# Last attention group and experts of a gated cross-attention block: routing in a bank of its own, weight transposes moved, hidden remainders all on VectorE

**Profile.** One profiled execution on the slowest core, in us unless ns is written; L12 is line 12 of the kernel. 1 busy time (PEld: TensorE's weight loads), 2 busy tenths in 40 slices (PEclk: granted clock), 3 DMA queues, 4 the chain that ended last, 5 costly groups with the idle time before them and its releaser, 6 DMA issues.

```text
span 419.1 us, 8916 instructions
## 1 busy us (share of the span) xinstructions
PE 378.0 (90%) x2822; PEld 346.7 (83%) x2822; DVE 289.0 (69%) x803; ACT 298.1 (71%) x962; POOL 229.0 (55%) x297
## 2 busy tenths in 40 slices
PE   7988999999999999999999999887799999999800
PEld 7977788988989989989989888676699999999800
DVE  2537676778878788788776776867756566566556
ACT  3679888887888888888897867645666666666531
POOL 5434534444774764763862643634235777777771
PEclk9999999999999999999999999995999999999975
DMA  6995000032031031030030030054501112220076
GB/s 188 227 205 152 27 0 26 3 86 58 16 107 39 11 106 38 13 100 13 13 102 14 15 113 2 20 155 141 177 1 39 50 53 60 60 63 27 23 224 200
DMA packets 48293, 31.06 MB, mean 74 GB/s; under 512 B 3037, under 2 KB 45291, under 8 KB 48256
## 3 DMA queue, kind: packets, MB, share of 16 engines
q1 hardware_dynamic: 42480, 24.82, 22.6%
q0 software_dynamic: 2304, 4.20, 2.8%
q10 hardware_dynamic: 3472, 1.58, 1.3%
HBM read 18.51 MB, written 12.62 MB: 74 GB/s over the span
## 4 chain that ended last, share of the span: by engine, by line
PE 64%; DVE 9%; SPq 8%; POOL 6%; issue 5%; DMA 4%; ACT 2%; DVEq 0%; POOLq 0%
PE pxb L831 12%; PE q L831 12%; PE yb L831 11%; PE sc L922 11%; PE sc L831 7%; PE tr L931 5%; SPq L356 4%; DVE px L1174 3%; POOL probs L521 3%; SPq L328 2%; PE sc L918 1%; DVE neg_max L1216 1%; DMA y_late<-ye,row_i 1%; PE rb L1123 1%; DMA xe<-x_slots 1%
## 5 line engine op out<-in xcount | busy, mean ns | idle before, releaser
L700 ACT ACTIVATE probs<-sc,neg_max 128x128 f32<-128x128 f32 x256 | 90.5, 366 | 31.3 <-DVE neg_max L1216 29.3
L521 POOL TENSOR_TENSOR probs<-probs,rsums 128x512 f32<-128x512 f32 x64 | 66.7, 1043 | 49.6 <-DVE rsums L1221 49.4
L922 PE MATMUL sc<-XT,q 128*128 128x128 f32 x512 | 67.6, 275 | 0.0
L831 PE MATMUL pxb<-probs_t,X 128*128 128x512 f32 x192 | 60.3, 422 | 4.0 <-DVE px L1174 3.9
L922 PEld LDWEIGHTS sc<-XT,q 128*128 128x128 f32 x512 | 62.7, 193 | 0.1
L1216 DVE TENSOR_REDUCE neg_max<-sc 128x4 f32<-128x512 f32 x64 | 44.2, 691 | 22.6 <-PE sc L922 17.3
L831 PE MATMUL q<-lat_t,A 128*128 128x256 f32 x360 | 57.0, 295 | 1.1 <-DVE lat_t L1174 0.9
L831 PE MATMUL yb<-px,Bw 128*128 128x256 f32 x384 | 55.2, 285 | 0.2 <-DVE px L1174 0.2
L1174 DVE TENSOR_TENSOR probs_t<-tr,probs_t 128x512 fp32r<-128x512 f32 x64 | 43.8, 685 | 14.6 <-ACT probs_t L708 13.9
L1395 DVE TENSOR_TENSOR hid_full<-silu,q 128x320 f32<-128x320 f32 x64 | 31.1, 487 | 32.4 <-ACT silu L796 32.4
L700 ACT ACTIVATION_READ_ACCUMULATOR probs<-sc,neg_max 128x1 f32 x256 | 52.1, 203 | 0.0
(11 more groups left out here) (191 smaller groups left out, 746.2 us busy)
## 6 DMA issues: line engine op xcount, KB each, us to landing
x_slots<-empty SPq DMA_DIRECT2D x1, 2580.0 KB, 21.3
xe<-x_slots SPq DMA_DIRECT2D x8, 322.5 KB, 3.3
y_tokens<-empty SPq DMA_DIRECT2D x1, 2048.0 KB, 26.0
ew_early<-in_L_ffn_wi_gate_dram SPq DMA_DIRECT2D x5, 256.0 KB, 2.8
ew_early<-in_L_ffn_wi_up_dram SPq DMA_DIRECT2D x5, 256.0 KB, 3.2
ew_early<-in_L_ffn_wo_dram SPq DMA_DIRECT2D x5, 256.0 KB, 3.9
tok<-in_ctx_dram SPq DMA_DIRECT2D x8, 128.0 KB
tok<-in_x_dram SPq DMA_DIRECT2D x8, 128.0 KB
```

Source lines behind the costliest of these rows:

```text
L521: pool.tensor_tensor(probs[:, i % 2], probs[:, i % 2], rsums[:, i % 2].unsqueeze(2).broadcast_to((P, PAIRS, P)), ALU.mult).then_inc(norm_d ...
L700: act.activation(probs[:, r, j], sc_bank[r][:, j * P:(j + 1) * P], ACT.Exp, bias=neg_max[:, r, j:j + 1], accum_out=sums[:, r, j:j + 1]).th ...
L831: mm = pe.matmul(o, w(a), v(b), start=start and t == 0, stop=stop and t == 2, **kw)
L922: mm = pe.matmul(s[:, j], flat(q[:, p, b, h:h + 2]), XT[:, p, b], start=False, stop=j == PAIRS - 1, skip_group_check=True)
```

**Timings so far.**

| what | us |
|---|---|
| time, median of three runs (lowest to highest) | 420.87 (420.42 to 422.75) |
| time of the profiled execution, and its span | 420.98, 419.1 |
| TensorE matmul busy | 378.0 |
| ScalarE busy | 298.1 |
| VectorE busy | 289.0 |
| GpSimd busy | 229.0 |
| busy of TensorE between 310 and 390 us | 80.0 of 80 |
| busy of TensorE between 260 and 310 us | 40.6 of 50 |
| first product of an expert starts at | 303.09 |

**Reference program.**

```
x [32, 64, 128]; 16 heads of 64; 8 experts of width 512; 2048 tokens
latents = layernorm(x)                              # inside: again with g2, b2
q       = ln(latents) @ Wq
k, v    = split([ln(ctx_1024), ln(latents)] @ Wkv)  # 128 keys in each of 32 batches
out     = softmax(mask(q k^T / 8)) v @ Wout
x1      = x + tanh(g_xattn) * out
xn      = layernorm(x1)
top-2 of 8 experts by softmax(xn @ gate_w.T)
for each choice k and expert e (at most 320 rows each):
    h = silu(rows @ wi_gate[e].T) * (rows @ wi_up[e].T)    # 512 wide
    y = h @ wo[e].T
x_out   = x1 + tanh(g_ffn) * (weighted sum of both choices' y)
```

**Patch.**

- The output projection of a group is spread over the next group's slots as two heads in each of eight (before: none, 2, 2, 2, 2, 3, 3, 2); in the last group as four heads in each of slots 0 to 3, and its own first eight heads in slot 7 (before: four there).
- The routing of the group ahead of the last uses the PSUM bank q1 in place of r, and is brought forward: its transposes come in slot 4, its norm in slots 5 and 6, its top 2 in slot 7. Three weight transposes are done in slots 1, 2 and 6 of the last group, the rest have more banks, and the last two are finished behind the first expert's input. The last product with the tokens goes to its own bank.
- The gate's logits are read by VectorE straight from PSUM, with no copy, in every group; the layer-norm statistics are taken in two slots and the mask one slot later.
- In the experts the remainders of all eight units are taken on VectorE; before, GpSimd took four and VectorE four.

```diff
...
-HEADS_OF_SLOT = {1: (0, 2), 2: (2, 4), 3: (4, 6), 4: (6, 8), 5: (8, 11), 6: (11, 14), 7: (14, 16)}
-HEADS_OF_SLOT_LAST = {1: (0, 4), 2: (4, 8), 3: (8, 11), 4: (11, 14), 5: (14, 16)}
+HEADS_OF_SLOT = {i: (2 * i, 2 * i + 2) for i in range(HALVES)}
+HEADS_OF_SLOT_LAST = {i: (4 * i, 4 * i + 4) for i in range(4)}
...
-        W_BANK = (sc_bank[0], q_bank[0], sc_bank[1], q_bank[1])
+        W_SLOTS = (1, 2, 6)
+        W_BANK = ((q_bank[0],) * 4 + (sc_bank[1], tr_bank, px_bank, sc_bank[0])
+                  + 3 * (q_bank[0], sc_bank[1], sc_bank[0], q_bank[1]) + (q_bank[0], sc_bank[1], px_bank, y_bank))
+        W_PARKED = 2
+        assert len(W_BANK) == len(W_TURNS)
+        LAST_MIX_BANK = sc_bank[0]
...
+        def mix_bank(v):
+
+            return LAST_MIX_BANK if isinstance(v, int) and v == LAST - 1 else px_bank
+
+        def chain_bank(n):
+
+            return q_bank[1] if isinstance(n, int) and n == NG - 2 else r_bank
+
+        def bank_used_by(t):
+
+            return max((a for a in range(t) if W_BANK[a] is W_BANK[t]), default=None)
...
                         ln_gain(g + 2, p)
                     if ln and i == 5:
                         ln_shift(g + 2, p)
+                    if not more and i == 5:
+                        token_rstd(g - 1)
+                        number_tokens(g - 1, 1 - p)
                     if tail and i == 5:
                         count_tokens(g - 2)
                     if tail and i == 6:
                         scatter(g - 2, p, 0)
-                    if not more and i == 6:
-                        token_rstd(g - 1)
-                        number_tokens(g - 1, 1 - p)
                     if tail and i == 7:
                         scatter(g - 2, p, 1)
                 if y and not tail:
             scatter(NG - 1, 1, 1)
             count_tokens(NG - 1)
 
-            def hidden_rest(e, f):
-
-                pool.wait_ge(hid_hi, e * UNITS + f + 1)
-                pool.tensor_tensor(hid[:, 0, 1, f], hid_full[:, f], hid[:, 0, 0, f].bitcast(F32),
-                                   ALU.subtract).then_inc(hid_lo[0], 1)
-
             def send_rows(e, p, c):
 
                 if isinstance(e, int) and e == E - 1:
 
             def expert(e, p, number):
                 first = isinstance(e, int) and e == 0
-                for f in range(FC):
-                    hidden_rest(e, f)
                 if not first:
                     if not (isinstance(e, int) and e == 1):
...
                     u = g * HALVES + i
                     if tail and i == 3:
                         copy_xnt(g - 2)
...
                         X_round(g + 1, 1 - p)
                     if tail and i == 4:
                         gate_ratio(g - 2)
-                    if y and i == (7 if more else 5):
+                    if y and i == (7 if more else 3):
                         copy_y(g - 1)
+                    if not more and i in W_SLOTS:
+                        weights_round(W_SLOTS.index(i))
...
+            probs_round(LAST - 1, 1, False)
             px_round(LAST - 2, 1, HALVES - 2)
-            probs_round(LAST - 1, 1, False)
-            weights_round(0)
-            copy_xnt(NG - 2)
+            gate_ratio(NG - 2)
+            weights_round(3)
             px_round(LAST - 1, 1, HALVES - 1)
-            weights_round(1)
-            gate_ratio(NG - 2)
+            weights_round(4)
+            weights_round(5)
             copy_y(NG - 1)
-            for t in range(2, 7):
-                weights_round(t)
+            weights_round(6)
+            weights_round(7)
             copy_xnt(NG - 1)
-            weights_round(7)
             weights_round(8)
             gate_ratio(NG - 1)
             act.activation(silu_warm[:], tanhs[:, 0:1], ACT.Silu)
-            for t in range(9, 3 * E):
+            for t in range(9, 3 * E - W_PARKED):
                 weights_round(t)
             turn_round(0, 0, 0)
             turn_round(0, 0, 1)
+            for t in range(3 * E - W_PARKED, 3 * E):
+                weights_round(t)
...
+                if mix_bank(v) is px_bank and not early:
                     pe.wait_ge(px_lo, v)
-                product(px_bank[:], lambda a: X[:, p, a, i % GB], lambda b: probs_t[:, i % 2, b], 512
+                product(mix_bank(v)[:], lambda a: X[:, p, a, i % GB], lambda b: probs_t[:, i % 2, b], 512
                         ).then_inc(px_done, 1)
...
+                if bank_used_by(t) is not None:
+                    pe.wait_ge(w_lo, bank_used_by(t) + 1)
+                if j == 0:
+                    pe.wait_ge(in_ew[e], 48)
+                for c in range(FC):
+                    mm = pe.transpose(W_BANK[t][:, c * P:(c + 1) * P], raw_weights(e)[:, j, c], ident[:])
+                mm.then_inc(w_turned, 1)
...
+                    if not more and i == 7:
+                        transpose_xn(g - 1, 1 - p)
...
-                    if not more and i == 6:
-
-                        pe.wait_ge(slot_done, g - 1)
+                    if not more and i == 4:
+
+                        pe.wait_ge(q_copied, NG * 8)
                         transpose_y(g - 1)
+                    if not more and i in W_SLOTS:
+                        turn_weights(W_SLOTS.index(i))
                     if not more and i == 7:
-                        out_heads(g, p, 0, HEADS // 4)
+                        route_logits(g - 1)
+                        out_heads(g, p, 0, HEADS // 2)
...
             mix(LAST - 2, NG - 1, 1, HALVES - 2, False)
             transpose_probs(LAST - 1, 1, False)
-            transpose_xn(NG - 2, 0)
-            turn_weights(0)
-            out_heads(NG - 1, 1, HEADS // 4, HEADS // 2)
-            mix(LAST - 1, NG - 1, 1, HALVES - 1, False)
-            turn_weights(1)
-            turn_weights(2)
-            route_logits(NG - 2)
-            out_heads(NG - 1, 1, HEADS // 2, 3 * HEADS // 4)
-            positions(NG - 2)
-            out_heads(NG - 1, 1, 3 * HEADS // 4, HEADS)
             turn_weights(3)
             turn_weights(4)
+            positions(NG - 2)
+            mix(LAST - 1, NG - 1, 1, HALVES - 1, False)
+            turn_weights(5)
+            out_heads(NG - 1, 1, HEADS // 2, HEADS)
+            turn_weights(6)
+            turn_weights(7)
+            transpose_y(NG - 1)
+            turn_weights(8)
+            transpose_xn(NG - 1, 1)
+            turn_weights(9)
+            route_logits(NG - 1)
             pe.wait_ge(slot_done, NG - 1)
-            transpose_y(NG - 1)
-            for t in range(5, 8):
-                turn_weights(t)
-            transpose_xn(NG - 1, 1)
-            route_logits(NG - 1)
-            turn_weights(8)
-            turn_weights(9)
+            turn_weights(10)
+            turn_weights(11)
             positions(NG - 1)
-            for t in range(10, 3 * E):
+            for t in range(12, 3 * E):
                 turn_weights(t)
             pe.wait_ge(slot_done, NG)
             turn(0, 0, 0, 1)
             turn(0, 0, 1, 1)
+            pe.wait_ge(w_lo, 3 * E - W_PARKED - 2)
             for _ in range(10):
-                pe.transpose(px_bank[:, 0:P], ident[:], ident[:])
+                pe.transpose(q_bank[1][:, 0:P], ident[:], ident[:])
...
+                if f == 0 and isinstance(e, int) and e == 0:
+                    pe.wait_ge(w_lo, 3 * E - W_PARKED + k + 1)
...
-                        pe.wait_ge(w_lo, 3 * E)
+                        pe.wait_ge(w_lo, 3 * E - W_PARKED)
...
+            def ln_stats_of(n, p, loads, batches):
+                dve.wait_ge(in_tok[p], loads * 48)
+                for b in batches:
+                    dve.bn_stats(stats[:, b], tok[:, p, b]).then_inc(stats_step, 1)
+
             def ln_stats(n, p, loads):
-                dve.wait_ge(in_tok[p], loads * 48)
-                for b in range(GB):
-                    dve.bn_stats(stats[:, b], tok[:, p, b]).then_inc(stats_step, 1)
+                ln_stats_of(n, p, loads, range(GB // 2, GB))
...
-            ROUTE = 6
+            ROUTE = 5
+
+            def logits(n, c):
+                return chain_bank(n)[:, c * E:(c + 1) * E]
...
-                step(dve.tensor_copy(flat(logits[:]), r_bank[:, 0:TC * E]))
                 apart(dve)
-                step(*(dve.max(top[:, c], logits[:, c]) for c in range(TC)))
+                step(*(dve.max(top[:, c], logits(n, c)) for c in range(TC)))
                 dve.tensor_tensor(gap[:], top[:, :, 1], top[:, :, 0], ALU.subtract).then_inc(gap_done, 1)
-                step(*(dve.max_index(top_i[:, c], top[:, c], logits[:, c]) for c in range(TC)))
+                step(*(dve.max_index(top_i[:, c], top[:, c], logits(n, c)) for c in range(TC)))
                 step(dve.tensor_copy(choice[:].rearrange("p (c k) -> p c k", k=TOP_K), top_i[:, :, 0:TOP_K]))
                 dve.wait_ge(counts_step, n * TC + 1)
...
                         ab_rest(4 + i)
                     if tail and i == 0:
                         residual(g - 2, p, h - 1)
```

(99 more changed lines are left out.)

5 lines of the change are left out of this document (removed).

**Predicted.** TensorE was taken as never idle between 310 and 390 us and nearly never in the attention loop. Gains of 1.0 + 1.3 + 1.5 + 0.4 for the loop = 4.2 gave 416.7 us, range 414.0 to 419.2.

**Outcome.** Run time went up by 0.52%.

The kernel became slower: 424.71 us as the median of 20 runs (422.22 to 426.15) against 422.78 us of the kernel before (20 runs, 419.42 to 424.26), a ratio of 1.0052 with a 95% interval of 1.0034 to 1.0069.

A forecast was written before the change was run, and what follows sets the result against it.

The forecast's parts named there:

- three places: Last attention group, 1.0 us; its serial routing up to the first expert's rows, 1.3 us; the tail's row stores, 1.5 us.
- The attention loop is nearly never idle, so an even spread of heads is worth some tenths: Attention loop: even head spread and logits read from PSUM each worth at most some tenths; 0.4 us counted for the loop.
- A bank of its own and the earlier slot remove the wait in the last group, 1.0 us: Last group: TensorE's 0.68 us wait for older routing and the late last normalisation both go; 1.0 us counted.
- The last group's routing chain gets 1.3 us shorter: Up to the first expert's rows: 0.97 us scatter gone, logits copy about 0.3, weight transposes out of the way; 1.3 us.
- Without its four remainders for each expert GpSimd's last row store starts 1.5 us earlier: Tail: two stores of the seventh expert go before 391.84, the last store starts at about 401.8; 1.5 us less.
- VectorE holds with all remainders: Experts: VectorE takes 4 x 0.48 us more for each, fills about 10 of 11.1 us, and should hold.
- The way to a slower kernel that I named: Experts: VectorE delays products 0.2 us on average in all 64 units, 13 us, giving about 429 us; chance of slower 0.05.

**Why the prediction was wrong.**

I forecast 416.7 us, 4.2 below, from three places; it came out 1.9 us above (424.71 against 422.78, medians of 20 runs). Of the 8.0 us between forecast and result 1.9 are in the base, since I started from 420.87, a median of three runs. The main cause is the last attention group: from its first row maximum to the copy of its y it takes 44.10 us after the change and 39.09 before, 5.0 us more, where I had counted 1.0 us less. It repeats: the two other profiles of kernels that leave this group as changed have 44.08 and 44.09. The second loss is in the first group, 2.3 us up to its end in the profile. 1.48 of them are a stretch at the low clock. The change itself adds that VectorE waits for a load a slot too early there: with the layer-norm statistics back in one slot, and the mask back, the kernel took 423.34 us, 1.4 less. A faster loop (2.73 us over the six groups in the middle) and a shorter way from the copy of y to the first product of an expert (2.4 us) hide most of the two.

- **The attention loop is nearly never idle, so an even spread of heads is worth some tenths.** Wrong by size, on the good side: the six groups in the middle went from 184.74 to 182.01 us, and with the old spread put back alone they took 183.95. Busy was read as full: TensorE was busy 39.5 us of 40 there, and the time still fell. Between the changed kernel and that one, the two heads put into slot 0 cost 0.22 us for each group and took 0.36 from slot 5, which lost one head, and 0.22 from slot 7, which lost none; slot 6, which lost one, kept its time. Why the gains fall so is not shown.
- **A bank of its own and the earlier slot remove the wait in the last group, 1.0 us.** This is the step that failed. The wait did go, but it was smaller than I read it: the 0.68 us stood on a row of weight loads, and the matmuls behind them had waited 0.24. And I looked only at what was removed; what the new places of the work would wait for stood in my sum at nothing. Four heads in each of slots 0 to 3 put the ninth head into slot 2, where TensorE waits 1.38 us for a remainder that VectorE takes behind the row maximum of that slot; with these heads one slot later the group's slots took 27.70 us in place of 29.30 and the kernel 423.49 (changed kernel 424.71; the difference is within the scatter). The three early weight transposes cost 1.25 us in the slots: without them there the slots took 28.05. And the norm of the group ahead stands at the head of slot 7, where TensorE waits 1.89 us for it and ScalarE's last exponentials start 1.9 us behind the row maximum that they need; with it taken out the stretch from the last row maximum to the last remainder took 9.40 us in place of 10.89. With the heads and the norm both put back the group still took 41.71 us; the weight transposes are 1.25 of the 2.6 left, and no run shows where the other 1.4 go.
- The Trainium skill (TensorE: Matmul & The Clock Gate, Part 2) says that TensorE pulls weight loads ahead but that "The MATMULs themselves stay in program order". The trace agrees: the transposes behind the waiting head had their input at 248.53 us, when GpSimd's normalisation ended, and started only behind its 12 matmuls, at 250.43.
- **The last group's routing chain gets 1.3 us shorter.** Right in mechanism and near in size: the stretch from the copy of y to the last slots (the chain of waits up to the place of each row at its expert) went from 10.76 to 9.21 us, and the store of the group ahead, 0.97 us, is out of it. Part of the 1.55 us is TensorE's clock, 0.72 in that stretch before and 0.83 after: a kernel with the same work there took 9.84 us at 0.68, so at a like clock I estimate the gain at 0.9 us. What I missed is that this gain and the loss of slot 7 are one trade: with that routing put back behind the last transposes the stretch took 10.01 us, at 0.83, and the kernel 425.5.
- **Without its four remainders for each expert GpSimd's last row store starts 1.5 us earlier.** Over-sized: 0.72 us, measured from the last SiLU. I let the first of the last five stores start with the copy of its rows; it starts 0.94 us after it ends, and four more follow at 1.28 us each. Nearly none of it reached the end: the last store to the end took 16.39 us and not 15.79.
- **VectorE holds with all remainders.** Right: the experts took 91.03 us (before 91.14), TensorE is busy 80.0 of the 80 us between 310 and 390, and VectorE 60.3 of them (before 48.8). That is 8.6 us of the 11.4 of an expert, where I had about 10 of 11.1. The way to a slower kernel that I named, VectorE holding up the experts, was not the one that came.
- Not in my sum at all was the split of the layer-norm statistics over two slots. VectorE's new wait of 2.49 us in the profile (4.12 in another kernel with the split) is for a load that the clearing of the DRAM buffers holds up. In the changed kernel's profile it lengthened the three slots there by 0.27 us only; over nine profiles they took 12.94 us on the mean with the split and 11.83 without.

What stays open: with the heads, the statistics, the mask and slot 7 all put back the kernel still took 424.51 us. So the stretches show what each placement costs, but no run shows that undoing them brings the time back, and runs scatter over 4 us. Part of the scatter is seen. The first slot (unit 0 to 1) takes 4.62 us in the kernel before and three of the variants, with a granted clock of 1.00 in the first 30 us. It takes 6.10 to 6.20 in the other five kernels, with 0.94. In the changed kernel six projection matmuls near 26 us took 1.65 us in place of 0.98. Without this stretch the two profiles would differ by 0.4 us and not 1.9. Whether the change makes the low clock likelier can't be told from one profile of each.

**What to carry to other kernels.**

Before work is moved into an earlier slot, ask of each operand which instruction of which in-order queue makes it, and what stands ahead of that one; the new wait is set there, not by the slot that looked free. In this kernel an instruction put at the head of ScalarE's or TensorE's slot held everything behind it (1.9 us in slot 7), so what is not needed soon goes last. A load that is waited for one slot earlier must be looked up in the first pass, when the queues are full, not in the steady state. And before two profiles are compared stretch by stretch, compare their granted clocks in each: here one and the same work took 9.21 or 9.84 us, and 4.62 or 6.1.

**What the runs showed of the hardware that I had not expected.**

- TensorE at 39.4 to 39.6 busy of 40 us in the loop still had 1.5% to give (184.74 to 182.01 us); evening out the heads over the slots gave 1.94 of these 2.73 us.
- The granted clock at the experts' start goes with TensorE's idle time ahead of it. In the changed kernel TensorE had waited 1.92 us for the first expert's rows, and its four transposes took 0.63 us at a clock of 1.00. With the routing of the group ahead put back it had waited 4.79 us, and they took 1.09 us at 0.50; the ten transposes of the identity behind them took 2.34 us in place of 1.25. In the seven other profiles too the short waits go with 0.63 us and the long ones with 0.94 us or more, but no run changes the wait alone.
- In five of the nine kernels TensorE's clock fell to 0.50 near 26 us, after 1.00 from the start, and the first slot took 6.1 us and not 4.62.
- The Trainium skill (TensorE: Matmul & The Clock Gate, Part 1) says that how many matmuls run at the low clock at a kernel's start varies from run to run of the same kernel. The low stretch here came at 26 us and not at the start, and no kernel was profiled twice, so no run shows whether it varies within one kernel.
